# Four layers of a graph network: GpSimd waits for TensorE once per batch in the gather loop

**Profiler page.** How to read it: one execution, slowest core, us unless ns; L and a number is a source line. 1 busy time by engine, 2 the same in 40 slices (tenths; PEclk the granted TensorE clock), 3 DMA queues, 4 the chain that set the end, 5 groups by cost and what they waited for, 6 DMA issues and landing times. The chain is left out here.

```text
span 6669.0 us, 85454 instructions
## 1 busy us (share of the span) xinstructions
PE 3561.5 (53%) x19032; PEld 2752.0 (41%) x19032; DVE 3479.4 (52%) x6921; ACT 1575.8 (24%) x3699; POOL 3955.5 (59%) x4526
## 2 busy tenths in 40 slices
PE   3433332245455555554667676766644676666661
PEld 2222222233333333333555555656633555555451
DVE  4444222225566666653666666778854444444445
ACT  1011000131111111131222222267740111111115
POOL 6666556655565655546666666488865555555552
PEclk6565565567777777775555555588876656666665
DMA  5555445424555555524555555489944555545552
GB/s 172 160 157 153 136 150 154 131 82 145 153 162 154 162 156 155 158 80 123 140 138 142 139 140 138 122 262 290 289 140 140 155 152 150 154 150 152 149 152 54
DMA packets 804105, 1015.40 MB, mean 152 GB/s; under 512 B 230791, under 2 KB 509457, under 8 KB 803988
## 3 DMA queue, kind: packets, MB, share of 16 engines
q1 hardware_dynamic: 454068, 466.36, 23.3%
q0 software_dynamic: 144320, 323.10, 18.7%
q10 hardware_dynamic: 205600, 224.71, 9.7%
HBM read 652.13 MB, written 361.61 MB: 152 GB/s over the span
## 5 line engine op out<-in xcount | busy, mean ns | idle before, releaser
L503 POOL DMA_INDIRECT L_gath<-tab_kv,src x832 | 787.4, 946 | 681.3 <-DVE L_pv L1294 428.1
L503 POOL DMA_INDIRECT L_gath<-tab,src x832 | 807.6, 971 | 572.0 <-DVE L_sent L846 324.7
L503 POOL DMA_INDIRECT L2a_gath<-tab_h,src x832 | 787.7, 947 | 481.0 <-issue 435.7
L503 POOL DMA_INDIRECT L_gath<-in_x,src x832 | 787.5, 947 | 475.4 <-issue 235.6
L638 ACT ACTIVATE L_back<-L_pB 128x512 f32<-128x512 f32 x624 | 365.6, 586 | 1386.7 <-remote 830.4
L621 DVE TENSOR_TENSOR_SCAN L_acc<-L_mask,L_acc,L_pT 128x512 f32<-128x512 bf16 x207 | 264.4, 1277 | 696.9 <-remote 640.0
L609 PE MATMUL L_pB<-ident,L_acc 128*128 128x128 f32 x2496 | 501.8, 338 | 232.0 <-issue 116.9
L609 PEld LDWEIGHTS L_pB<-ident,L_acc 128*128 128x128 f32 x2496 | 390.1, 178 | 412.7 <-issue 407.8
L1216 PE MATMUL L_pR<-L_pv,L_same 128*128 128x132 f32 x1664 | 375.4, 390 | 287.1 <-issue 130.6
L958 PE MATMUL L2a_pZ<-w_M,L2a_hid 64*128 64x1 f32 x1664 | 386.1, 350 | 244.1 <-DVE L2a_z L999 201.9
L958 PEld LDWEIGHTS L2a_pZ<-w_M,L2a_hid 64*128 64x128 f32 x1664 | 370.0, 325 | 344.2 <-issue 278.2
(11 more groups left out here) (286 smaller groups left out, 7599.6 us busy)
## 6 DMA issues: line engine op xcount, KB each, us to landing
run<-L_back ACTq DMA_DIRECT2D x416, 256.0 KB
L_seed<-seed SPq DMA_DIRECT2D x416, 256.0 KB
run<-L_back ACTq DMA_DIRECT2D x208, 264.0 KB
seed<-L_zeros SPq DMA_DIRECT2D x208, 256.0 KB
sent<-L2a_gath ACTq DMA_DIRECT2D x208, 256.0 KB
L_sent<-sent SPq DMA_DIRECT2D x208, 256.0 KB
run<-L_back SPq DMA_DIRECT2D x208, 256.0 KB
L_mask<-same SPq DMA_DIRECT2D x208, 128.0 KB
```

What stands on the lines that cost most here:

```text
L503: gp.indirect_dma_start(out=gath[k][:, t, :], out_offset=None, in_=table, in_offset=bass.IndirectOffsetOnAxis(ap=g["src"][:, tile:tile + 1 ...
```

**Starting point.**

| | before |
|---|---|
| median of 3 runs | 6658.26 us |
| profiled execution | 6670.73 us |
| its span | 6669.0 us |
| GpSimd busy (the DMA issues count) | 3955.5 us, 59% |
| TensorE busy (matmuls) | 3561.5 us, 53% |
| VectorE busy | 3479.4 us, 52% |
| ScalarE busy | 1575.8 us, 24% |
| DMA traffic | 1015.40 MB, mean 152 GB/s |

**Computes.**

```python
edge_index = jnp.stack([src, dst])
x = _layernorm(x + _L0_gnn_ref(x, edge_index, L0_gnn_weight), axis=-1)      # mean of x[src]
x = _layernorm(x + _L1_gnn_ref(x, edge_weight, src, dst, ...), axis=-1)     # edge MLP, segment max
x = _layernorm(x + _L2_gnn_ref(x, edge_index, ...), axis=-1)                # gated, normalised sum
x = _layernorm(x + _L3_gnn_ref(x, edge_index, ...), axis=-1)                # 4-head attention
```

**Patch.** From batch 32 of a pass on, GpSimd waits once per batch, ahead of one gather, until TensorE has given a signal of the batch that begins `behind` tiles earlier. `behind` is 11 in L0 (the signal is the turn of the gathered rows), 7 in L1 and 8 in L2a (the turn of the seed rows), and 5 in L3 (the spreading of the destinations). The wait for the buffer stays.

```diff
+PACED = 32
@@
-def gatherer(gp, g, table, gath, s_gath, s_go, s_free, s_copied=None):
+def gatherer(gp, g, table, gath, s_gath, s_go, s_free, s_pace, behind, s_copied=None):
@@
         gp.sem_inc(s_go, 1)
         for t in range(BT):
             tile = n * BT + t
+            if n >= PACED and (tile - behind) % BT == 0:
+                gp.wait_ge(s_pace, (tile - behind) // BT + 1)
             gp.indirect_dma_start(out=gath[k][:, t, :], out_offset=None, in_=table,
@@ L0
-            gatherer(gp, g, d["x"], gath, s_gath, s_go, s_turn)
+            gatherer(gp, g, d["x"], gath, s_gath, s_go, s_turn, s_turn, 11)
@@ L1
-            gatherer(gp, g, g["tab"], gath, s_gath, s_go, s_sent)
+            gatherer(gp, g, g["tab"], gath, s_gath, s_go, s_sent, s_turns, 7)
@@ L2a
-            gatherer(gp, g, g["tab_h"], gath, s_gath, s_go, s_turn, s_aside)
+            gatherer(gp, g, g["tab_h"], gath, s_gath, s_go, s_turn, s_turns, 8, s_aside)
@@ L3
-            gatherer(gp, g, g["tab_kv"], gath, s_gath, s_go, s_pv)
+            gatherer(gp, g, g["tab_kv"], gath, s_gath, s_go, s_pv, s_dst, 5)
```

**Forecast.** It took GpSimd's gathers plus waits for loads to bound the gather passes: 4543 us against 3520 at GpSimd's pace leaves 1020, one eighth recovered, so 6658 - 130 gives about 6530 us, 8 chances in 10 between 6300 and 6700.

**Outcome.** New time over old: 0.9597, so faster.

The kernel after took 6390.1 us, the median of 4 runs (6388.06 to 6394.94), against 6660.9 us before: a ratio of 0.9597, 95% interval 0.9581 to 0.9614, so 271 us less. The profiled execution took 6388.06 us, its span 6386.4 us.

A forecast was written before the change was run, and what follows sets the result against it.

The forecast's parts named there:

- The surplus is waiting for loads: Four gather passes: time above GpSimd's own 5.0 us a batch is load waits; 332 us in 600 us of first pass.
- When the loads are late the gathers stop earlier, the loads have the engines to themselves: From batch 32 of each pass: the shorter GpSimd lead makes loads and stores come more evenly, over 176 of 208 batches.
- One eighth of 1020 us, 130 us: Batches after 32 in four passes: evener traffic recovers about one eighth of the 1020 us above GpSimd's own pace.
- GpSimd's own 5.0 us a batch: Gather passes: GpSimd alone, 0.944 us a gather plus 0.31 us between two; 3520 us for the batches acted on.
- The first 32 batches stay as they are: First 32 batches of each gather pass: no change in time, as the wait acts only on the other 176 of 208.
- The other side, a gather that lands late, with the lead so short, and stands on the path: Gather passes: 0.2 us lost in each of 704 batches gives 6799 us; slower by over 0.3% had chance 0.21.

**Why the prediction was right in direction and wrong in size and cause.**

- **The main cause.** GpSimd issued its gathers in long rows, one straight after the other, and beside these rows TensorE's signals to the other engines came microseconds late and in bunches. In a stall of the second gather pass (L1) of the kernel before, VectorE and ScalarE started on matmuls that had ended 9 to 12 us earlier, within 0.02 us of the recorded signal, and six signals came within 0.31 us, 2.7 us after the last gather. The change makes GpSimd wait once a batch and so breaks the rows: in L1 from a mean of 12.6 gathers to 7.0, and in the fourth pass (L3) from 32% of the gathers in rows of 12 or more to none. That went with 139 us less in L1 and 96 in L3, out of 282 us between the two profiled executions. What shows that the rows cost the time is the kernel before with nothing but short clears on GpSimd between the gathers, and no wait for another engine. With four clears together after every eighth gather it came to a ratio of 0.9666, and with the same clears one before every second gather to 0.9536, faster than the change itself at 0.9597 (each against the kernel before on its own chip).
- **How far the path is shown.** Both kernels with clears also slow GpSimd's own pace, from 5.0 us a batch to 6.06 and 5.8, so they do not tell shorter rows from a slower pace. The change with 16 tiles more of lead does in L1: at the full pace within a row, with rows of 6.8 gathers on average, L1 took 1444 us. The late signals are shown for the kernel before. In the fastest kernel L1's signals were as late (494 of 596 recorded ones by over 1 us, against 300 of 454 before), but they came evenly: 17 stretches of over 4 us without one, against 101. In L3 the change lowered neither the number of late signals (395 of 583, against 325 of 588) nor that of such stretches (109, against 102), so by what path its 96 us came is not shown.
- **"The surplus is waiting for loads", most likely the mask load: wrong.** The 332 us that the trace called remote were taken for late DMAs. They are 35 waits of VectorE's running sum in the first gather pass (L0, 700 to 1300 us), and 30 of them, 272 us, end within 0.03 us after a recorded signal of TensorE. With the gathers cut to 64 bytes a row (50 MB in place of 323) the kernel took 6680 us beside 6679 us, and that wait stayed, 369 us.
- **"When the loads are late the gathers stop earlier, the loads have the engines to themselves": the step that failed.** It is true that the gathers stop earlier; but it made the shorter lead, and less competition with the loads, the gain, and the runs deny both. That the direction came out right by this argument was luck. With the change kept and the lead made 16 tiles longer, L1 took 1444 us against 1439 with the short lead and 1578 before. In L3 the change moved the lead over VectorE's product hardly at all (a mean of 10.4 tiles before, 10.2 after) and still gained 96 us.
- **"One eighth of 1020 us, 130 us": the mis-sized term.** The kernel was forecast at 6530 us and took 6390. The eighth was a guess without a row behind it; 271 us came. Of the 282 us between the profiled executions some 220 came after batch 32, over a fifth of the 1020. That the time lies in the stated range of 6300 to 6700 us owes to the width of the range. GpSimd's own 5.0 us a batch were not reached by any run: the change came to 6.0 in L0, L1 and L2a and 6.5 in L3.
- **"The first 32 batches stay as they are": wrong by 60 us.** VectorE's first 32 spreading scans in L1 came 7.5 us apart before and 6.7 after, as GpSimd stops at its own batch 32 while VectorE is still some batches behind. VectorE began its batch 32 sooner after the pass's first gather by 14, 25, 14 and 6 us in the four passes. In L0 that is most of the 18 us gained.
- **The other side, a gather that lands late, with the lead so short, and stands on the path: real, but paid for.** In L0, 700 to 1300 us, TensorE waits 239 us for gathers that it did not wait for before, while VectorE's wait for the scan called remote falls from 332 to 219. L0 gained only 18 us. With GpSimd waiting for VectorE's signals at the same short leads, L2a went from 2005 to 2081 us; 8 tiles more of lead gave 2062 us on a chip that is 1.1% faster, which is nothing back beyond the chip's difference, so those runs do not show that late gathers cost that time.
- **Which signal is waited for matters in three of four passes.** With VectorE's signals the whole had a ratio of 0.9881 in place of 0.9597; L3 alone kept its gain (1529 us). Why VectorE's signal leaves the rows of L1 at 10.8 gathers is not settled.

**What stays open.** By what path the issuing of gathers holds TensorE back is not shown, nor whether the write or the signal is held, nor why the fastest kernel gains though its signals are as late. Shorter rows and a slower pace of GpSimd were told apart in L1 only. It was not tried whether other work of GpSimd, without gathers, does the same.

**What to carry to other kernels.**

When several engines stand still together and the trace blames no instruction, set the end of the producing matmul beside the recorded update of its semaphore, and look at what GpSimd does in between. A stream of indirect DMAs that is faster than its consumers need should not be issued flat out: a clear before every second gather cost GpSimd 0.41 us per two gathers here (2.91 us in place of 2.50) and made the whole 4.6% faster. The delay then sets the pace itself: L0 and L1 went at the 5.8 us a batch that it leaves. A test that takes bytes away but keeps the issues tells in one run whether the bytes matter. To learn how late a signal was, count the batches along both engines: the last matmul before the wait ended need not be the one that was waited for.

**What the runs showed of the hardware.**

- TensorE's semaphore updates were recorded up to 12.7 us after their matmuls beside unbroken gathers (one each 1.25 us), and with a median of 3.6 us also beside gathers with a clear before every second; those of VectorE and ScalarE 0.01 us after the end of their instructions, in the same stretches.
- SyncE is slowed too. In L1 of the kernel before, about half of its moves and DMA issues took over 0.6 us when GpSimd had issued four gathers in the 5 us before, and 4% when it had issued two; typical lengths are 0.70 us against 0.33 for an issue and 0.03 for a move. With a clear before every second gather 9% of them took over 0.6 us in all of L1, against 23% before. ScalarE's issues were not slowed.
- A clear of 0.54 us put between two gathers delayed the second by 0.41 us, as the idle time between them fell from 0.30 us to 0.17.
- The number of bytes in a gather did not matter to its issue: it took 945 ns for 64 bytes a row and 944 to 946 ns for 512 to 1024.
